# Attention's weights and tables made in the router's block, its buffers' constants in the first expert stage, k_t's first pieces on ScalarE's queue, and blocks without a GpSimd drain

## The diff under test

- The loads, transposes and copies of attention's weights (`wraw`, `wt`, `wp`) and of the rotary tables (`rot`, `wide`, `turn_t`) move from attention's block to the router's. The loads go by ScalarE's queue, and ScalarE makes the copies from PSUM that VectorE made before.
- The constants of `val`, `q_t` and `k_t` are set by GpSimd in the first expert stage: `val` and the first `q_t` ahead of its first write, and one further `k_t` or `q_t` buffer after each of its first five writes (`clear` below). VectorE's `clear` calls in attention go. `k_t` is filled as fp32 words that hold two bf16 ones.
- The twelve pieces of row 0's `k_t` and their `kept` write are issued on ScalarE's queue; all others stay on SyncE's.
- All four kinds of block are opened with `no_gpsimd_drain=True`.

```diff
+VW, NV = 32, DH + 1
+TWO_ONES = float(np.array([0x3F803F80], np.uint32).view(np.float32)[0])
...
+                wraw = sb("wraw", [P, 4, D], to=own)
+                rot = sb("rot", [P, TPB, 2 * DH], to=own)
+                wide = sb("wide", [P, 2, TPB, D], to=own)
+                p_w = ps("p_w", [P, L], to=own)
+                p_wide = [ps(f"p_wide{n}", [P, L], to=own) for n in range(2)]
+                w_in, w_done, w_ready = sem("w_in"), sem("w_done"), sem("w_ready")
+                wide_ready, turn_done, turn_ready, wp_ready = (sem(m) for m in ("wide_ready", "turn_done", "turn_ready", "wp_ready"))
+
+                with nc.Block(no_gpsimd_drain=True) as block:
...
+                        pe.wait_ge(w_in, 48)
+                        for a in range(4):
+                            last = pe.transpose(p_w[:, a * P:(a + 1) * P], wraw[:, a, :], ident[:])
+                        last.then_inc(w_done, 1)
+                        pe.wait_ge(wide_ready, 2)
+                        for n in range(2):
+                            for j in range(TPB):
+                                last = pe.transpose(p_wide[n][:, j * P:(j + 1) * P], wide[:, n, j, :], ident[:])
+                            last.then_inc(turn_done, 1)
                         chunk(0)
...
+                        act.dma_start(rot[:], rope.rearrange("(j p) c -> p j c", p=P)).then_inc(w_in, 16)
+                        act.dma_start(wraw[:, 0:3, :], w_qkv.rearrange("(a e) d -> e a d", e=P)).then_inc(w_in, 16)
+                        act.dma_start(wraw[:, 3, :], w_out).then_inc(w_in, 16)
+                        act.wait_ge(w_done, 1)
+                        act.activation(wt[:], p_w[:], ACT.Copy).then_inc(w_ready, 1)
+                        lo, hi = slice(0, DH // 2), slice(DH // 2, DH)
+                        for k in range(2):
+                            plain, swapped = (wp[:, k, n, :].rearrange("p (a g d) -> p a g d", a=2, d=DH) for n in range(2))
+                            w = p_w[:, k * D:(k + 1) * D].rearrange("p (g a d) -> p a g d", a=2, d=DH)
+                            act.activation(plain, w, ACT.Copy)
+                            act.activation(swapped[:, :, :, lo], w[:, :, :, hi], ACT.Copy)
+                            act.activation(swapped[:, :, :, hi], w[:, :, :, lo], ACT.Copy).then_inc(wp_ready, 1)
+                        for n in range(2):
+                            act.wait_ge(turn_done, n + 1)
+                            act.activation(turn_t[n][:], p_wide[n][:], ACT.Copy).then_inc(turn_ready, 1)
                         chunk(0)
...
                         fill_pads(pool, pads, pad_ready)
+                        hold(pool, w_in, 48, passed)
+                        for n in range(2):
+                            pool.tensor_copy(wide[:, n].rearrange("p j (r d) -> p j r d", d=DH),
+                                             rot[:, :, n * DH:(n + 1) * DH].unsqueeze(2).broadcast_to((P, TPB, H, DH)))\
+                                .then_inc(wide_ready, 1)
                         hold(pool, pad_ready, 3, passed)
...
+        def clear(pool, i):
+
+            if i < 0:
+                for k in range(3):
+                    pool.memset(val[k][:], 0.0).then_inc(val_set, 1)
+                hold(pool, val_set, 3, passed)
+                for k in range(3):
+                    by_head = val[k][:, 0:TPB * H * NV].rearrange("p (j h d) -> p j h d", j=TPB, d=NV)
+                    pool.memset(by_head[:, :, :, DH:DH + 1], 1.0).then_inc(val_set, 1)
+            if i < 5:
+                k = (i + 1) // 2
+                if i % 2:
+                    pool.memset(q_t[k][:], 0.0).then_inc(rows_set, 1)
+                else:
+                    pool.memset(k_t[k][:].bitcast(F32), TWO_ONES).then_inc(rows_set, 1)
...
-                        over_blocks(pool, 0, send, 0)
+                        if n == 0:
+                            clear(pool, -1)
+
+                        def send_and_clear(i, k):
+                            send(i, k)
+                            if n == 0 and isinstance(i, int) and i < RING:
+                                clear(pool, i)
+                        over_blocks(pool, 0 if n else RING, send_and_clear, 0)
                         for k in range(RING):
...
-                def clear(e, n):
-
-                    e.memset(q_t[n][:], 0.0).then_inc(rows_set, 1)
-                    e.memset(k_t[n][:], 1.0).then_inc(rows_set, 1)
...
-                with nc.Block() as block:
+                def spread(queue, b, k):
+
+                    hold(queue, parts_ready[k], b + 1, passed)
+                    hold(queue, s_done, GH * STEPS * (b - 2), passed)
+                    to = (q_t, k_t)[k][b % 3]
+                    order = ((0, 0, 0, 1, 1, 2), (0, 1, 2, 0, 1, 0))[k]
+                    hold(queue, rows_in[k], 192 * (b - 1), passed)
+                    queue.dma_start(kept[b % 2][k], parts[k][:]).then_inc(parts_out[k], 16)
+                    hold(queue, parts_out[k], 16 * (b + 1), passed)
+                    kept_rows = kept[b % 2][k].rearrange("(a g d) s t -> a s d g t", a=2, d=DH)
+                    for a in range(2):
+                        for n in range(6):
+                            at = a * SLOT + n * DH
+                            queue.dma_start(to[at:at + DH, :, :], kept_rows[a, order[n]]).then_inc(rows_in[k], 16)
...
+                with nc.Block(no_gpsimd_drain=True) as block:
 
                     @block.sync
                     def _(sp):
-                        sp.dma_start(wraw[:, 0:3, :], w_qkv.rearrange("(a e) d -> e a d", e=P)).then_inc(w_in, 16)
-                        sp.dma_start(wraw[:, 3, :], w_out).then_inc(w_in, 16)
-                        sp.dma_start(rot[:], rope.rearrange("(j p) c -> p j c", p=P)).then_inc(w_in, 16)
...
-                                spread(b + 2, 0)
-                                spread(b + 2, 1)
+                                spread(sp, b + 2, 0)
+                                if b + 2:
+                                    spread(sp, b + 2, 1)
...
-                        pool.wait_ge(w_in, 48)
-                        for n in range(2):
-                            pool.tensor_copy(wide[:, n].rearrange("p j (r d) -> p j r d", d=DH),
-                                             rot[:, :, n * DH:(n + 1) * DH].unsqueeze(2).broadcast_to((P, TPB, H, DH)))\
-                                .then_inc(wide_ready, 1)
-                        for k in range(3):
-                            pool.memset(val[k][:], 0.0).then_inc(val_set, 1)
-                        pool.wait_ge(val_set, 3)
-                        for k in range(3):
-                            pool.memset(by_head(val[k])[:, :, :, DH:DH + 1], 1.0).then_inc(val_set, 1)
-
...
-                        dve.wait_ge(w_done, 1)
-                        dve.tensor_copy(wt[:], p_a[:]).then_inc(w_ready, 1)
-                        dve.wait_ge(w_ready, 1)
-                        lo, hi = slice(0, DH // 2), slice(DH // 2, DH)
-                        for k in range(2):
-                            plain, swapped = (wp[:, k, n, :].rearrange("p (a g d) -> p a g d", a=2, d=DH) for n in range(2))
-                            w = wt[:, k * D:(k + 1) * D].rearrange("p (g a d) -> p a g d", a=2, d=DH)
-                            dve.tensor_copy(plain, w)
-                            dve.tensor_copy(swapped[:, :, :, lo], w[:, :, :, hi])
-                            dve.tensor_copy(swapped[:, :, :, hi], w[:, :, :, lo]).then_inc(wp_ready, 1)
-                        clear(dve, 0)
...
                                             rotate_and_split(dve, Order(dve, rot_step0), 0, 1)
-                                            clear(dve, 1)
-                                            clear(dve, 2)
...
-                        for n in range(2):
-                            act.wait_ge(turn_done, n + 1)
-                            act.activation(turn_t[n][:], (p_b, p_o)[n][:], ACT.Copy).then_inc(turn_ready, 1)
...
-                                act.wait_ge(val_set, 6)
...
                                     projected(b + 2, 4)
+                                    if b + 2 == 0:
+                                        spread(act, 0, 1)
...
-                        pe.wait_ge(w_in, 48)
-                        for a in range(4):
-                            last = pe.transpose(p_a[:, a * P:(a + 1) * P], wraw[:, a, :], ident[:])
-                        last.then_inc(w_done, 1)
-                        pe.wait_ge(wide_ready, 2)
-                        for n in range(2):
-                            for j in range(TPB):
-                                last = pe.transpose((p_b, p_o)[n][:, j * P:(j + 1) * P], wide[:, n, j, :], ident[:])
-                            last.then_inc(turn_done, 1)
-
-                        reader = {"a": (w_ready, 1), "b": (turn_ready, 1)}
+                        reader = {"a": (negT_ready, 0), "b": (hnT_ready, 0)}
...
+        wt = sb("wt", [P, 4 * D])
```

(21 more changed lines are left out.)

## The computation

```python
x = x + mirror_of_chosen(layernorm(x))     # the 128 best-scored tokens of a sequence get x[511 - index]
x = x + moe(layernorm(x), centroids, ...)  # 8 experts, argmax routing, layernorm, 128 -> 512 relu -> 128
x = x + attention_b(layernorm(x))          # below
x = x + moe(layernorm(x), centroids, ...)

def attention_b(x):                        # 16 heads of 8 features, rotary q and k
    q, k, v = jnp.split(jnp.einsum('bld,ed->ble', x, w_qkv), 3, axis=-1)
    q, k = rope(q), rope(k)                # x * cos + rot(x) * sin
    scores = jnp.einsum('blhd,bmhd->bhlm', q, k) * scale
    out = jnp.einsum('bhlm,bmhd->blhd', softmax(scores), v).reshape(B, L, D)
    return jnp.einsum('bld,ed->ble', out, w_out)
```

## Where the time went without the edit

| what | value |
|---|---|
| time, median of 3 runs | 1517.57 us (1516.8 to 1518.55) |
| the profiled execution | 1516.53 us, span 1514.7 us |
| TensorE matmul busy | 1195.3 us (79%) |
| VectorE, ScalarE, GpSimd busy | 1128.1, 895.9, 651.8 us |
| granted TensorE clock, 340 to 360 / 400 to 440 / 440 to 500 us | 0.53 / 0.50 / 0.71 |
| load `xb<-x`, issue to landing, median | 3.8 us |
| write `kept<-parts`, issue to landing, median | 2.9 us |
| first indirect write of the router | 101.69 us |
| last indirect write of the router; next block's first load issued | 186.09; 194.92 us |
| last indirect write of attention; next block's first load issued | 1348.48; 1359.90 us |
| last indirect write of the second expert stage | 1506.08 us |

### One profiled run, no edit

The page is one execution under the profiler, slowest core; times in us unless marked ns, Lnnn a source line. Parts: engine busy times, 40 slices in busy tenths (PEclk is TensorE's granted clock), DMA queues, the critical chain, the costliest instruction groups (busy, mean ns, idle before and its releaser), DMA issues. The chain is left out here.

```text
span 1514.7 us, 32921 instructions
## 1 busy us (share of the span) xinstructions
PE 1195.3 (79%) x8239; PEld 616.6 (41%) x8240; DVE 1128.1 (74%) x3361; ACT 895.9 (59%) x2005; POOL 651.8 (43%) x766
## 2 busy tenths in 40 slices
PE   4145279992189899999989989989998988719997
PEld 4135279991022223233233323323322322219997
DVE  6898356654478998898898889889889886236664
ACT  4256245550004777777777777777777777705564
POOL 3227735551243145355435535635543522144554
PEclk8655589995557999999999999999999999959999
DMA  7022423320321332232233124233223310023332
GB/s 237 0 85 94 129 82 102 102 87 25 69 48 41 53 74 52 61 64 71 52 64 86 51 55 88 54 69 64 74 49 64 71 36 23 7 71 98 102 103 66
DMA packets 92186, 107.03 MB, mean 71 GB/s; under 512 B 12523, under 2 KB 77348, under 8 KB 92068
## 3 DMA queue, kind: packets, MB, share of 16 engines
q1 hardware_dynamic: 80064, 78.27, 22.9%
q0 software_dynamic: 10752, 26.30, 5.1%
q10 hardware_dynamic: 1252, 1.08, 0.3%
HBM read 61.74 MB, written 43.07 MB: 69 GB/s over the span
## 5 line engine op out<-in xcount | busy, mean ns | idle before, releaser
L1105 DVE TENSOR_REDUCE neg<-p_max 128x1 f32<-128x512 f32 x1024 | 677.8, 680 | 118.8 <-PE p_max L1341 118.2
L1248 ACT ACTIVATE prob<-p_s 128x512 f32<-128x512 f32 x1024 | 562.8, 599 | 241.4 <-PE p_s L1313 234.1
L1341 PE MATMUL p_max<-k_t,q_t 48*128 48x512 bf16 x1024 | 336.9, 398 | 68.1 <-DVE neg L1105 35.8
L1313 PE MATMUL p_s<-q_t,k_t 64*128 64x512 bf16 x1024 | 334.4, 385 | 29.1 <-ACT prob L1248 27.3
L1327 PE MATMUL p_o<-prob,val 128*32 128x512 f32 x2048 | 273.8, 606 | 10.5 <-ACT o_t L1254 9.5
L782 ACT ACTIVATE hid<-p_hid,pack 128x128 f32<-128x128 f32 x576 | 164.2, 368 | 177.8 <-PE p_hid L742 177.8
L1341 PEld LDWEIGHTS p_max<-k_t,q_t 48*128 48x128 bf16 x1024 | 72.2, 94 | 393.3 <-DVE neg L1105 336.7
L751 PE MATMUL p_res<-w_sb,hid 128*128 x1152 | 155.1, 278 | 1.3 <-DVE res L709 1.1
L742 PE MATMUL p_hid<-xn_t,w_blk 128*128 128x128 f32 x1152 | 155.3, 279 | 0.0
L697 DVE COPY w_blk<-w_sb 128x512 f32 x144 | 61.5, 427 | 120.9 <-PE p_hid L742 85.0
L742 PEld LDWEIGHTS p_hid<-xn_t,w_blk 128*128 128x128 f32 x1152 | 143.2, 195 | 0.2 <-issue 0.2
(11 more groups left out here) (228 smaller groups left out, 1533.2 us busy)
## 6 DMA issues: line engine op xcount, KB each, us to landing
x_blk<-sorted SPq DMA_DIRECT2D x144, 128.5 KB, 2.0
kept<-parts SPq DMA_DIRECT2D x32, 384.0 KB, 2.9
q_t<-kept SPq DMA_DIRECT2D x192, 64.0 KB
k_t<-kept SPq DMA_DIRECT2D x192, 64.0 KB
xb<-x SPq DMA_DIRECT2D x16, 256.0 KB, 3.8
xr<-x SPq DMA_DIRECT2D x16, 256.0 KB, 3.2
q_t<-neg_t SPq DMA_DIRECT2D x192, 4.0 KB
sorted<-pads SPq DMA_DIRECT2D x2, 1028.0 KB, 7.3
```

Source lines behind the costliest of these rows:

```text
L1105: dve.tensor_reduce(neg[:, j, 2 * g + a:2 * g + a + 1], max_bank(n)[:], AX.X, ALU.max, negate=True)\
L1248: act.activation(prob[s % 2][:, k, :], p_s[k % 2][:], ACT.Exp, scale=SCALE)\
L1313: pe.matmul(p_s[k % 2][:], k_t[b % 3][rows, h // 2, t * P:(t + 1) * P], q_t[b % 3][rows, h // 2, :], start=True, stop=True).then_inc(s_don ...
L1341: pe.matmul(max_bank(n)[:], q_t[b % 3][rows, g, j * P:(j + 1) * P], k_t[b % 3][rows, g, :], start=True, stop=True).then_inc(max_done, 1)
```

## Measured

The kernel now needs 2.2% less time.

The changed kernel took 1482.07 us (median of six runs, 1480.15 to 1486.65), against 1516.3 us for the kernel before on the same chip: a ratio of 0.9777, 95% interval 0.9761 to 0.9793. That is 34.2 us less, where some 26 us less were forecast.

| stretch | before, us | after, us | difference |
|---|---|---|---|
| start to the router's first indirect write | 101.69 | 103.23 | +1.5 |
| router's first to end of its last write | 85.36 | 81.60 | -3.8 |
| silence to the first load of the experts | 7.87 | 2.53 | -5.3 |
| first expert stage, first load to end of last write | 147.20 | 155.01 | +7.8 |
| silence to attention's first VectorE instruction | 7.71 | 1.78 | -5.9 |

The account below looks back on a forecast made before the run. Where the change acts, fills and drains between blocks, not any engine's throughput, were taken to set the time. The sum was 1517.6 - 10 - 7 - 12 + 3 = 1491.6 us, predicted as 1492, range 1480 to 1504.

Parts of the forecast that it names:

- 3 us of costs: First expert stage and router: 2 us for fills beside the expert blocks, 1 us for GpSimd's two copies holding VectorE.
- Earlier statistics, 10 us: Attention's start: statistics wait only for the load of x, starting near 353.7 instead of 363.90 us, 10 us gained.
- k_t's pieces on ScalarE's queue, 7 us: Attention, first row: k_t's write and pieces leave 10 us earlier on ScalarE's own queue; sharing engines leaves 7 us gained.
- The later fills on VectorE were hidden: Attention: the two later buffer clears on VectorE were hidden behind the wait for the first row's pieces; no gain counted.
- The drain, 12 us: Block ends: of 7.7 us silence after a last write, 3.5 us is drain, at three to four boundaries, 12 us gained.
- The fills in the expert stage, 2 us: First expert stage: six half-size GpSimd fills beside blocks where VectorE feeds TensorE, delaying GpSimd's sends, cost 2 us.
- The router's start, 1 us: Router: table work ends near 83.5, before ScalarE's first use; two 1.16 us GpSimd copies may hold VectorE 1 us.
- The way to the other side: Drain nearly free, pieces no sooner, fills and router's work stall VectorE: 15 us against 10, 1523 us; slower given 0.03.

## Afterwards

### Why the direction and the range held, and where the sum was wrong

The forecast was 1491.6 us, 26.0 less than 1517.6, from 10 us for earlier statistics, 7 us for k_t's pieces on a second queue, 12 us for the drains, less 3 us of costs. The time was 1482.07 us, inside the range of 1480 to 1504 but near its low end. The main cause of the gain is the drain: the kernel before with the drain left out and nothing else changed took 1491.81 us against 1516.73, 24.9 of the 34.2 us. In its trace the silences after the four blocks' last writes were 22.4 us shorter and the router's writes 3.8 us.

- **Earlier statistics, 10 us: right.** From attention's entry to the first statistics 14.07 us became 3.05, 11.0 us less. Attention's start no longer loads and copies weights or fills buffers; it waits for the load of x only.
- **k_t's pieces on ScalarE's queue, 7 us: right.** From VectorE's last part of k to the first maxima 25.69 us became 19.07. With only this undone the kernel took 1487.43 us, 5.4 us more than changed, and the stretch took 24.5 us; so the queue gave 5.4 of the 6.6 us, and what gave the other 1.2 us is not shown. The gain came from what could start sooner: k's write left when ready and not behind q_t's twelve pieces. The Trainium skill, "DMA: Bandwidth & Descriptors", section "Issuing engines are not separate DMA queues", has it that two issuing engines share the same DMA engines and save only issue time. The trace agrees that they share: k_t's pieces took 14.4 us to the maxima beside q_t's and 12.0 us alone. But it shows more saved than issue time: on one queue k's write was issued 3.5 us later, and its pieces 8.5 us behind it instead of 4.4.
- **The later fills on VectorE were hidden: right in order, not shown to be free.** With q_t and k_t filled on VectorE again, the last two pairs ended at 381.8 us, ahead of the first maxima at 392.9. But the pieces took 24.4 us to the maxima in that trace and 19.4 in the changed kernel's. With all pieces on one queue they took 25.3 to 27.4 us in the four traces with the fills beside them and 24.9 in the one without.
- **The drain, 12 us: the step that failed, by size.** The prediction split the 7.7 us silence after a block's last indirect write into landing and drain and gave the drain 3.5 us at three to four blocks. Without the drain 1.8 to 2.5 us of silence are left (4.9 after attention), landing and barrier together, and the drain takes 5.3 to 5.9 us at each of four blocks, the program's end among them: 22.4 us. The program's end was a boundary like the others: 7.65 us of silence became 2.08.
- **A gain that the prediction did not have: 3.8 us in the router.** In the kernel before, three indirect writes of GpSimd start 0.01 or 0.02 us behind an addition of VectorE and take 2.12 us instead of 0.96. Without the drain at the end of setup, where it costs no silence, the write starts 0.04 to 0.11 us ahead of the addition and the three waits go. With that one drain put back the drainless kernel's trace has the three waits again, and its router's writes take 85.4 us instead of 81.6. Its time, 1495.72 us instead of 1491.81, was measured on another chip, and against the kernel before on each chip the intervals overlap. How a drain ahead of the router moves them is not shown.
- **The fills in the expert stage, 2 us: the second step that failed, by size.** The stage got 7.8 us longer. The prediction took all six fills for half of a 3.54 us fill of 4096 elements; q_t's are written as 4096 bf16 elements and take 3.53 us each, and only k_t's, as 2048 fp32 words, take 1.82. VectorE's weight copy beside them is held to the end of the fill, 3.96 and 2.26 us instead of 0.43, and TensorE waits for it. After the longest wait, 2.03 us, its granted clock also fell from 1.00 to 0.50 for some 3 us, which the prediction had no term for. With q_t filled as words the stage was 4.1 us shorter, and with both kinds of fill off GpSimd 8.8 us shorter.
- **The router's start, 1 us: nearly right.** The table work on ScalarE ended at 82.2 us, before its first use at 86.5. The prediction read the two copies on GpSimd as 1.16 us each; 1.16 us is both together, 0.61 each. They lengthened VectorE's first steps by 0.7 us; the other 0.8 us of the stretch's 1.5 us lie ahead of the router.
- **The way to the other side.** It needed a nearly free drain, pieces that land no sooner, and 15 us of stalls. Neither of the first two came, and the stalls were 8.5 us.

The errors partly cancelled: 10.4 us too little for the drains and 3.8 us for the writes, against 5.8 us too little cost for the fills. That the time lies inside the range is in part luck: with the fills at the cost forecast, the same gains would have given some 1476 us (an estimate from these stretches), below its lower end of 1480. The two kernels with shorter fills or none there came to 1480.15 and 1480.97 us, as their pieces landed later.

### What to carry to other kernels

Look at the silence after the last indirect write of each block, the program's end too: with waits on the writes' semaphores in the kernel, GpSimd's drain on top of them cost 5.3 to 5.9 us each time here. Work moved to an idle engine is not free when it holds up the busy one, as the fills did here with VectorE's copies: write fills on GpSimd in the widest type that fits, and outside a stage where VectorE's copies feed TensorE. When a stretch that the change does not touch moves by some microseconds, compare the start times of two engines there to the hundredth of a microsecond before calling it noise.

### What was not expected of the hardware

- The drain's price hardly depends on the block: 5.3, 5.9, 5.5 and 5.6 us after 64, 72, 64 and 72 indirect writes. After setup, which has none and where GpSimd had been idle since 43.9 us, it costs no silence: 0.45 us pass there with it and 0.5 without.
- An indirect write started 0.01 or 0.02 us behind VectorE's pair of additions with both inputs in SBUF took 2.12 us, one started 0.04 to 0.18 us ahead took 0.96, one started 1.08 to 1.15 us behind, near the pair's end, 0.98 to 1.05, and the additions took 1.27 to 1.28 us each time. By the Trainium skill, "SBUF — State Buffer", section "Who interferes with whom", a VectorE instruction with two SBUF inputs contends with a GpSimd instruction that reads SBUF. The trace fits, as the indirect write's rows and row numbers lie in SBUF. The same section also tells of a probe in which `tensor_tensor` did not stall a DMA; here, in each of three traces, three indirect writes right behind one were 1.16 us late, and the measurement decides.
- A fill on GpSimd costs by element, not by byte: 4096 bf16 took 3.53 us, 4096 fp32 words (the router's `pads`) 3.54, and 2048 fp32 words over the same bytes as the 4096 bf16 1.82.
- The 24 pieces on two queues took 19.4 us in the changed kernel, 21.9 with q_t's fills as words and 24.4 with the fills on VectorE, with the same DMAs in each. No run tells why, and the spread of 5.0 us is larger than the 4.1 us that the shorter fills took off the expert stage.
